# Gated cross attention with a ternary feed-forward: P times V in strips of 32 columns, a branch hint, and an earlier normalisation of x

## What was changed

Each head's P times V is a matmul of its own: 32 columns of v, 57 columns of P, and a result in 32 partitions; four of them stand side by side in the array. The result holds no unused half, so VectorE copies it in one instruction, and `head_one` goes. The hardware loops over pairs get `hint_back_edge=True`. In the even period VectorE takes moments and normalisation of the next x ahead of and after the first two maxima, and GpSimd its reciprocal root first.

```diff
-        ps_o = psum[:, 6, 0:NG * RP].rearrange("p (g n) -> p g n", g=NG)
+        ps_o = psum[:, 6, 0:NG * RM].rearrange("p (g n) -> p g n", g=NG)
...
+        def loop(eng, start, end):
+            return nc.Fori(start, end, engines=[eng.engine], hint_back_edge=True)
...
-            with eng.Fori(first, B // 4) as t:
+            with loop(eng, first, B // 4) as t:
...
-            with eng.Fori(B // 4, B // 2 - 1) as t:
+            with loop(eng, B // 4, B // 2 - 1) as t:
...   (GpSimd)
                 def period(b, j, t, late):
                     ffn = not isinstance(b, int) or b >= 1
+                    if j == 0 and more_pairs(t, 1):
+                        rstd(last, t + 1)
                     if ffn:
...
-                    if j == 0 and more_pairs(t, 1):
-                        rstd(last, t + 1)
...   (VectorE)
                 def heads_out(p, n, g):
                     dve.wait_ge(p.o, NG * n + g + 1 + ONE)
-                    dve.tensor_scalar(o_t[:, g, :], ps_o[:, g, 0:RM], head_one[:, 0:1], 1.0, ALU.mult, ALU.mult).then_inc(own_o, 1)
-                    dve.wait_ge(own_o, 1)
-                    dve.scalar_tensor_tensor(out=o_t[:, g, :], in0=ps_o[:, g, RM:RP], scalar=head_one[:, 1:2], in1=o_t[:, g, :],
-                                             op0=ALU.mult, op1=ALU.add).then_inc(p.oe, 1)
-                    dve.sem_clear(own_o)
+                    dve.tensor_copy(o_t[:, g, :], ps_o[:, g, :]).then_inc(p.oe, 1)
...
                 def even(b, t, late):
...
+                    if more_pairs(t, 1):
+                        moments(last, t + 1, 32 * (t + 2) + ONE)
                     negated_max(last, n0, 0, 0)
                     negated_max(last, n0, 0, 1)
+                    if more_pairs(t, 1):
+                        normalise(last, t + 1, (t + 1) * (2 * NBLK) + RB)
                     second_half(last, n1, 0, 0)
...
                     heads_out(last, b, 1)
-                    if more_pairs(t, 1):
-                        moments(last, t + 1, 32 * (t + 2) + ONE)
                     if not late:
                         weights(b)
                     k_half(m, 0, 1, 1)
                     v_chunk(m, 0, 1, 3)
-                    if more_pairs(t, 1):
-                        normalise(last, t + 1, (t + 1) * (2 * NBLK) + RB)
                     second_half(last, n1, 2, 0)
...   (TensorE, in weighted)
                     for j in range(MJ):
-                        for e in range(2):
-                            w = 128 * g + PW * e
-                            mm = pe.matmul(ps_o[PW * e:PW * e + PW, g, :], v[:, slot, j, w:w + PW], prob_t[:, g % 2, e, j, :],
+                        for h in range(HPG):
+                            w = 128 * g + HD * h
+                            mm = pe.matmul(ps_o[HD * h:HD * h + HD, g, :], v[:, slot, j, w:w + HD],
+                                           prob_t[:, g % 2, h // 2, j, RM * (h % 2):RM * (h % 2) + RM],
                                            start=(j == 0), stop=(j == MJ - 1))
                     mm.then_inc(p.o, 1)
```

More of the change, by code:

```diff
@@ L107, in gated_cross_attention_bit_ffn @@
         w_cols, w_now = sb("w_cols", [128, B]), sb("w_now", [128, 1])
-        head_col, head_one = sb("head_col", [128, 2]), sb("head_one", [128, 2])
+        head_col = sb("head_col", [128, 2])
         gates_in = sb("gates_in", [128, 2])
@@ L179, in gated_cross_attention_bit_ffn @@
         e_x1, e_mom, e_xc, e_x1b, e_max, e_out = sem("e_x1"), sem("e_mom"), sem("e_xc"), sem("e_x1b"), sem("e_max"), sem("e_out")
-        own_ident, own_var, own_dve, own_w, own_o = sem("own_ident"), sem("own_var"), sem("own_dve"), sem("own_w"), sem("own_o")
+        own_ident, own_var, own_dve, own_w = sem("own_ident"), sem("own_var"), sem("own_dve"), sem("own_w")
         met_pe, met_pool, met_sp, met_slow = sem("met_pe"), sem("met_pool"), sem("met_sp"), sem("met_slow")
@@ L559, in _ @@
                 act.activation(gates[:], gates_in[:], ACT.Tanh).then_inc(a_gate, 1)
-                act.wait_ge(a_head, 4 * HPG)
+                act.wait_ge(a_head, 2 * HPG)
                 def turned(p, n):
@@ L731, in _ @@
                         dve.memset(head_col[HD * i:HD * i + HD, e:e + 1], SCALE if i % 2 == e else 0.0).then_inc(a_head, 1)
-                        dve.memset(head_one[HD * i:HD * i + HD, e:e + 1], 1.0 if i % 2 == e else 0.0).then_inc(a_head, 1)
                 dve.wait_ge(a_mrow, 16)
@@ L735, in _ @@
                 dve.wait_ge(a_zero, 3)
-                dve.wait_ge(a_head, 4 * HPG)
+                dve.wait_ge(a_head, 2 * HPG)
                 def moments(p, n, arrived):
```

## What the kernel has to compute

```python
# x (32,224,512), ctx (32,750,384), 16 heads of 32; FFN 512 -> 2048 -> 512
q  = layernorm(x) @ Wq.T;  k, v = split(ctx @ Wkv.T)
a  = softmax(where(pad_mask, q * d**-0.5 @ k.T, -1e9))      # pad_mask per query row
x  = x + tanh(g_xattn) * (a @ v)
h  = gelu(bitlinear(layernorm(x), w1, b1))                  # rmsnorm, 8-bit x, ternary w
out = x + tanh(g_ffn) * bitlinear(h, w2, b2)
```

## Baseline

| | |
|---|---|
| median of 3 runs | 1956.11 us (1955.83 to 1957.03) |
| profiled execution, its span | 1957.18 us, 1955.4 us |
| TensorE matmul busy | 1883.3 us, 96% |
| VectorE, ScalarE, GpSimd busy | 1225.1, 1000.7, 793.6 us |
| 500 to 900 us: TensorE, VectorE, ScalarE busy | 393.4, 235.2, 170.2 of 400 us |
| mean granted TensorE clock | 0.989 |

### Its profile

One profiled execution on the slowest core, in us unless ns is written; L12 is line 12 of the kernel. 1 busy time (PEld: TensorE's weight loads), 2 busy tenths in 40 slices (PEclk: granted clock), 3 DMA queues, 4 the chain that ended last, 5 costly groups with the idle time before them and its releaser, 6 DMA issues. The chain is left out here.

```text
span 1955.4 us, 40353 instructions
## 1 busy us (share of the span) xinstructions
PE 1883.3 (96%) x13866; PEld 1463.8 (75%) x13923; DVE 1225.1 (63%) x2151; ACT 1000.7 (51%) x1639; POOL 793.6 (41%) x1091
## 2 busy tenths in 40 slices
PE   6999999999999999999999999999976999999998
PEld 6888888888888888888888888888863555555553
DVE  3556566565655565655555555656556888888885
ACT  3444444444444444444443444444335888888885
POOL 1134344433333343556565554556462322222222
PEclk9999999999999999999999999999987999999999
DMA  4132222222223222222222233222123322222221
GB/s 150 39 90 78 70 74 70 81 70 81 70 79 110 85 75 70 76 70 74 74 84 70 75 100 87 86 70 70 47 66 110 98 80 83 79 82 80 82 82 39
DMA packets 83693, 154.17 MB, mean 79 GB/s; under 512 B 9726, under 2 KB 24062, under 8 KB 83510
## 3 DMA queue, kind: packets, MB, share of 16 engines
q1 hardware_dynamic: 83310, 153.24, 25.9%
q10 hardware_dynamic: 328, 0.25, 0.0%
HBM read 112.99 MB, written 40.81 MB: 79 GB/s over the span
## 5 line engine op out<-in xcount | busy, mean ns | idle before, releaser
L590 ACT ACTIVATE prob<-psum,nmax 114x750 f32<-114x750 f32 x256 | 225.2, 884 | 266.1 <-DVE nmax L764 266.1
L769 DVE TENSOR_TENSOR k_l<-psum,k_h 128x376 fp32r<-128x376 f32 (+1 forms) x256 | 139.6, 545 | 283.1 <-ACT k_h L581 283.0
L261 POOL TENSOR_TENSOR f_x<-f_c,f_x 112x512 f32<-112x512 f32 x64 | 76.1, 1189 | 561.7 <-DMA f_c<-vmean_rows 538.4
L581 ACT ACTIVATE k_h<-psum 128x376 fp32r<-128x376 f32 (+1 forms) x256 | 123.8, 484 | 338.6 <-PE psum L1038 337.2
L1038 PE MATMUL psum<-y_h,wkv_h 128*128 128x376 f32 (+1 forms) x768 | 277.2, 361 | 1.0 <-DVE q_l L757 1.0
L764 DVE TENSOR_REDUCE nmax<-psum 114x1 f32<-114x750 f32 x256 | 228.4, 934 | 58.7 <-PE psum L1027 54.5
L1038 PE MATMUL psum<-y_l,wkv_h 128*128 128x376 f32 (+1 forms) x768 | 256.1, 334 | 0.0
L1038 PE MATMUL psum<-y_h,wkv_l 128*128 128x376 f32 (+1 forms) x768 | 256.0, 333 | 0.0
L1048 PE MATMUL psum<-wkv_h,y_h 128*125 128x512 f32 x576 | 237.4, 412 | 0.7 <-DVE wkv_l L825 0.7
L1048 PE MATMUL psum<-wkv_l,y_h 128*125 128x512 f32 x576 | 228.0, 396 | 0.0
L1048 PE MATMUL psum<-wkv_h,y_l 128*125 128x512 f32 x576 | 227.5, 395 | 0.0
(11 more groups left out here) (122 smaller groups left out, 3415.2 us busy)
## 6 DMA issues: line engine op xcount, KB each, us to landing
y<-in_ctx_t SPq DMA_DIRECT2D x32, 1125.0 KB, 6.0
w_part<-in_w_t SPq DMA_DIRECT2D x32, 512.0 KB, 7.0
x_rows<-f_x SPq DMA_DIRECT2D x64, 224.4 KB, 2.7
x<-x_rows SPq DMA_DIRECT2D x56, 256.5 KB, 2.7
f_x<-in_x SPq DMA_DIRECT2D x64, 224.0 KB, 5.5
out_rows<-yo SPq DMA_DIRECT2D x56, 256.0 KB, 2.0
xq_rows<-f_q SPq DMA_DIRECT2D x64, 112.0 KB, 2.6
xq<-xq_rows SPq DMA_DIRECT2D x56, 128.0 KB, 2.2
```

The costliest lines, as they stand in the source:

```text
L581: act.activation(k_h[:, g, s0:s1], ps_proj[k_bank[par][g, hf]][:, 0:s1 - s0], ACT.Copy).then_inc(a_kh, 1)
L590: act.activation(prob[:, e, :], ps_score[e][0:RP], ACT.Exp, bias=nmax[:, i:i + 1], accum_out=den[:, i:i + 1]).then_inc(p.exp, 1)
L769: dve.tensor_tensor(k_l[:, g, s0:s1], ps_proj[k_bank[par][g, hf]][:, 0:s1 - s0], k_h[:, g, s0:s1].bitcast(F32), ALU.subtract).then_inc(a_k ...
```

## On the chip

Run time went down by 4.3%.

The changed kernel takes 1871.88 us (median of 4 runs, 1868.88 to 1875.94), the one before 1956.15 us: 84 us less, a ratio of 0.957 with the interval 0.9551 to 0.9588.

The account below looks back on a forecast made before the run. TensorE was taken to set the pace through the attention. From 1956 us, 14 us for waits and 10 us for P times V were taken off, giving about 1932 us, range 1885 to 1965 us.

Parts of the forecast that it names:

- the cost of starting a pass: P times V on TensorE: 25 to 28 ns per start, 1.2 to 1.35 us per block, about 10 us gain in all.
- the way to 1870 us: P times V: strips wholly parallel, some 0.7 us per block, kernel near 1870 us; no chance of its own given.
- the hint: Branch hint at the loops over pairs of batches: brings little, as TensorE shows no large gap there; no size given.
- the normalisation: Moments and normalisation of next x moved to the even period's start: nearly all 15.0 us of waits go, 14 us counted.
- the gap of 0.92 us: TensorE waits 0.92 us for turned P's second half before the even period's last scores; 15.0 us of such waits in all.
- The start of the period: Even period's start: VectorE waits some 2.7 us there, room for moved work; first exponential about 0.9 us later, covered by projections.
- Copying the result in one VectorE instruction instead of two: P times V result on VectorE: the second instruction per group goes, off the path; no gain counted.

## Review

### Why the prediction was wrong

The kernel fell from 1956.15 to 1871.88 us. The direction was right, the size was not: 24 us were forecast, 84 us measured.

**Main cause.** Four heads' P times V run side by side in four strips of 32 columns of the array, each with a stream of 57 columns instead of 114. A block of one head group takes 0.74 us instead of 1.32 us, and there are 128 of them: 74 us. Two runs show the mechanism. With the same 48 passes sent to one strip after another, the block took 2.02 us and the kernel 2027.5 us (one execution). With strips that each stream all 114 columns, the block took 1.31 us, no shorter than before, in spite of the same number of passes and weight loads as after. The Trainium skill, page "TensorE: Matmul & The Clock Gate", section "Part 3: Packing small matmuls", states that small matmuls with tile positions of their own run concurrently in the array, and gives a measured factor of 2.38 for three column tiles of 32 with 512 columns. This case's traces agree that they run side by side: 2.02 us against 0.74 us is a factor of 2.7 for four strips with 57 columns. No run here has three.

**The step that failed: the cost of starting a pass.** The prediction held that no row showed passes started closer than about 45 ns, estimated 25 to 28 ns for each of the 48, and so gave a block 1.2 to 1.35 us and all blocks together 10 us of gain. Measured were 12.7 ns on average, 0.74 us and 74 us. The 45 to 50 ns were a mean over two halves of the array, not a limit on starts: each half takes a pass of 114 columns about every 99 ns (1.14 us over 23 starts, times two). The trace of the kernel before did show closer starts. The first two passes of its block at 701.51 us, one per half, start within 7 ns of each other, and so do about half of all passes of P times V after the one ahead. The mean was set by the stream of 114 columns; that a start can follow the one ahead within 7 ns stood in the single starts. The prediction did name the way to 1870 us, strips that are wholly parallel with some 0.7 us per block, but left it outside its range.

**Second failure: the hint.** The prediction read from the kernel before that TensorE has no large gap between pairs, and concluded that the hint brings little. For that kernel it holds: with the hint alone the kernel took 1962.04 us, 6 us more than without. But the strips lengthen the loop body. In the stretch of 100 to 500 us TensorE starts 3089 matmul passes and 3084 loads before, thus about 1380 per pair of 89.34 us, and 4203 and 4202 after, about 1760 per pair of 83.64 us. With the strips and no hint, the code was fetched anew (150 packets of instructions for 28), TensorE stood still for 1.8 to 2.4 us at each of 13 jumps back, 26.7 us in all, and its clock fell to 1.2 GHz for some microseconds behind them. That kernel took 1937.96 us, and the same with the hint 1895.32 us: 43 us, more than half of the 74 us by which the blocks are shorter. The Trainium skill, page "Runtime: NRT & Kernel Launch", section "Instruction fetch mechanics", states that a taken branch whose target is not at hand forces a fetch before execution goes on, and that TensorE's instruction memory holds 2048 instructions, filled in blocks of 16 KiB. The packets agree (2.46 MB / 150 = 16.4 kB), and so do the stalls. What the runs show is this. The kernel before read no packet of this queue from 135 to 770 us, while its loop ran; the strips without the hint read nine in one pair; the strips with the hint, as long a list, read none from 120 to 730 us. In both kernels that read the code again only TensorE's list had grown. So the longer list needs the hint, but it can be held without reading: the length alone does not force it. At which length the reading begins was not measured.

**What held: the normalisation.** The prediction gave 14 us to the gap of 0.92 us ahead of the last scores of the even period. That move alone gave 1941.37 us, 15 us less. On top of strips and hint it gives more, 1895.32 to 1871.88 us, 23 us: TensorE, now faster, waited 1.28 us instead of 0.92 us for the same VectorE work, and the waits for prob_t fell from 20.3 to 1.8 us; the other 5 us are not accounted for. The move did two things at once: it took the work out of the way, and the normalisation itself fell from 2.00 to 0.55 us. This second saving, 1.45 us, is more than the gap of 0.92 us, so which of the two closed the gap is open. The start of the period took in the moved work, as predicted: behind it VectorE still waits 1.24 us for the first turned P.

**The parts together.** Strips alone 18 us, normalisation alone 15 us, hint alone 6 us in the wrong direction: 27 us by addition, against 84 us measured. Added one on top of the other they give the whole: strips 18 us, then the hint 43 us, then the normalisation 23 us. The strips need the hint, and the faster TensorE makes VectorE's late half of P dearer. Copying the result in one VectorE instruction instead of two was not tried alone; the prediction put it off the path, and TensorE's wait for the copied result was one of 0.8 us in the whole kernel before and of 0.4 us after.

### What to carry to other kernels

Matmuls with a narrow result can stand side by side in the array, and a block of them was here as long as the stream through the busiest strip; order them so that neighbours go to different strips (0.74 us against 2.02 us for the same passes). When a change makes an engine's loop body longer, look at the packets of instructions and at the gaps at the jump back, and try the branch hint together with the change: alone it was worth minus 6 us here, with the strips plus 43 us. Do not read the price of a start from a mean over passes that run side by side: look at a window short enough to hold the first few (two passes within 7 ns, where the mean was 50 ns). Parts that looked worthless or small in the kernel before are to be judged in the kernel after.

### What was not expected of the hardware

- Small fp32 passes of 125 x 32 weights and 57 columns start every 12.7 ns on average over four strips, each with a weight load of its own; the four of a round start about 7 ns apart. Where one strip works alone, a pass follows every 49 to 52 ns.
- A gap of TensorE at the jump back costs nearly twice its length: of 3.48 us per pair, 1.91 us were the gap and 1.57 us went with the lower clock behind it.
- With the hint, the code of the long loop body was not only fetched earlier but hardly fetched at all: 33 packets for 150.
- VectorE's normalisation of 114 x 512 took 1.99 to 2.00 us in 15 of 16 cases in the kernel before, and 0.55 us in the other. In the 15 GpSimd was subtracting y all the while; in the one (the first row below) it was not. In the changed kernel none of the 16 meets that subtraction, and all take 0.55 us. The product of 114 x 1 ahead of it went from 555 to 150 ns on average. GpSimd's three subtractions next to the late normalisation took 5.46 us, and 4.45 us elsewhere (648.54 us). So the two engines hinder each other by these traces; no run moved one of them alone.

```profile
12.50 0.55 DVE L750 TENSOR_SCALAR xa<-xa,x_mv,x_keep 114x512 f32<-114x512 f32 x1
695.48 5.46 POOL L456 TENSOR_TENSOR y_l<-y,y_h 128x750 fp32r<-128x750 f32 x3
```
